# Writing out the layer and group loops of a Fourier operator, with the image split moved to other engines

### What does this kernel compute?

```python
x = coords @ fc0_w + fc0_b                       # lift: 3 -> 32 channels, 64 images of 64x64
x = transpose(x, (0, 3, 1, 2))
for sw, cw, cb in four layers:
    x_ft = rfft2(x, norm='ortho')                # spectral convolution on 20x20 modes
    out_ft[:, :, :20, :20] = einsum('bixy,ioxy->boxy', x_ft[:, :, :20, :20], sw)
    x1 = irfft2(out_ft, s=(64, 64), norm='ortho')
    x2 = einsum('bchw,oc->bohw', x, cw) + cb
    x = gelu(x1 + x2)
x = gelu(x @ fc1_w + fc1_b)                      # head: 32 -> 64 -> 1
h = (x @ fc2_w + fc2_b)[..., 0]                  # the operator part ends here
h = concatenate([h, txt], axis=1)                # token part, not touched by the change
h = h + attention(layernorm(h))                  # linear attention and an MLP
h = h + experts(h)                               # top 2 of 8 experts
```

### Which lines change?

- On all engines the loops over groups and layers are written out in Python, so that no engine jumps in the operator part; the group and the layer are constants.
- The copies `conv_hl` and `bias` go; the instructions read `conv_all[:, l]` and `bias_all[:, l]`.
- The images of the first group are loaded ahead of the weights' stores. GpSimd splits these in four parts, before the constants are ready, and makes the lift's weights once for all groups (in a buffer of their own).
- The images of later groups are split beside the head: at steps 22, 24, 26 and 28 of 32 ScalarE copies a part to the high half and VectorE subtracts the low half.
- The turns of the first quarter stand between the lift's chunks from the seventh on, instead of behind all sixteen.

```diff
-        lift_w = v_out[0:XK, 0, 0, :, :]...
+        lift_w = sb("lift_w", [XK, 2, GQ, 128], F16)
-        conv_hl = sb("conv_hl", [128, 2, 2, 128], F16)
-        bias = sb("bias", [128, 2], F32)
+        X_PARTS = 4
+        TURN_AT = 6
+        X_STEPS = (22, 24, 26, 28)
+        def x_part(t, part):
+            return t[:, PIX // X_PARTS * part:PIX // X_PARTS * (part + 1)]
 # SyncE
+            load_x(0)
             store_split(0)
...
             for l in range(1, LAYERS):
                 store_split(l)
-                if l == 1:
-                    load_x(0)
...
-                with sp.Fori(0, LAYERS) as l:
+                for l in range(LAYERS):
                     passes(g, l)
...
-            with sp.Fori(0, GROUPS - 1) as g:
+            for g in range(GROUPS - 1):
                 group(g)
 # GpSimd
-            def split_x(g):
-                pool.wait_ge(x_loaded, g * 48 + 48)
-                nc.gpsimd.tensor_copy(x_half, x_in)...
-                ... the lift's weights, 8 tensor_tensor ...
-                nc.gpsimd.tensor_tensor(x_half[64:XK, :], x_in[64:XK, :], x_half[64:XK, :], ALU.subtract)...
-            pool.wait_ge(consts_ready, 1)
-            split_x(0)
+            pool.wait_ge(x_loaded, 48)
+            for part in range(X_PARTS):
+                nc.gpsimd.tensor_copy(x_part(x_half, part), x_part(x_in, part)).then_inc(x_high, 1)
+            pool.wait_ge(x_high, X_PARTS)
+            for part in range(X_PARTS):
+                nc.gpsimd.tensor_tensor(x_part(x_half, part)[64:XK, :], ..., ALU.subtract).then_inc(x_low, 1)
+            pool.wait_ge(consts_ready, 1)
+            ... the lift's weights, 8 tensor_tensor, once ...
-            with pool.Fori(1, GROUPS) as g:
-                split_x(g)
 # ScalarE, head
+                    if next_x and n in X_STEPS:
+                        if n == X_STEPS[0]:
+                            act.wait_ge(x_loaded, g * 48 + 96)
+                        at = X_STEPS.index(n)
+                        nc.scalar.activation(x_part(x_half, at), x_part(x_in, at), ACT.Copy).then_inc(x_high, 1)
 # ScalarE, group (VectorE alike, with the odd turns)
-            with act.Fori(0, GROUPS) as g:
+            def group(g, last=False):
                 for n in range(CHUNKS):
...
-                for n in range(0, 8, 2):
-                    copy_turned(first_turn(g, 0, 0), n)
+                    m = n - TURN_AT - 1
+                    if 0 <= m < 8 and m % 2 == 0:
+                        copy_turned(first_turn(g, 0, 0), m)
...
-                with act.Fori(1, LAYERS - 1) as l:
+                for l in range(1, LAYERS - 1):
 # VectorE
-            def layer_consts_of(l, half):
-                nc.vector.tensor_copy(conv_hl[:, half, :, :], conv_all[:, bass.ds(l, 1), :, :]...)
-                nc.vector.tensor_copy(bias[:, half:half + 1], bias_all[:, bass.ds(l, 1)])
+                    if next_x and n in X_STEPS:
+                        at = X_STEPS.index(n)
+                        dve.wait_ge(x_high, g * X_PARTS + X_PARTS + at + 1)
+                        nc.vector.tensor_tensor(x_part(x_half, at)[64:XK, :], ..., ALU.subtract).then_inc(x_low, 1)
 # TensorE
-                pe.wait_ge(layer_consts, p * 2 + 2)
-                three(bank(banks + u), [conv_hl[:, half, s, :] ...
+                three(bank(banks + u), [conv_all[:, l, s, :] ...
-            with pe.Fori(0, GROUPS) as g:
+            for g in range(GROUPS):
...
-                pe.wait_ge(head_copied, g * 2 + FIRST)
-                for n in range(8):
-                    turn_at(g, 0, 0, n)
+                    if n == TURN_AT:
+                        pe.wait_ge(head_copied, g * 2 + FIRST)
+                    if 0 <= n - TURN_AT < 8:
+                        turn_at(g, 0, 0, n - TURN_AT)
...
-                with pe.Fori(1, LAYERS - 1) as l:
+                for l in range(1, LAYERS - 1):
```

More of the change, by code:

```diff
@@ L124, in build_operator @@
         v_out = sb("v_out", [128, 2, 2, KYB, HB * C], F16)
-        lift_w = v_out[0:XK, 0, 0, :, :].rearrange("p y n -> p (y n)").rearrange("p (s q n) -> p s q n", s=2, q=GQ)
+        lift_w = sb("lift_w", [XK, 2, GQ, 128], F16)
         act32 = sb("act32", [128, 3, 1024], F32)
@@ L174, in build_operator @@
         x_loaded = sem("x_loaded")
-        lift_step = sem("lift_step")
-        lift_ready = sem("lift_ready")
-        layer_consts = sem("layer_consts")
+        lift_set = sem("lift_set")
+        x_high = sem("x_high")
+        x_low = sem("x_low")
         pixels_turned = sem("pixels_turned")
@@ L226, in build_operator @@
         HCH = CHUNKS // 2
-        LIFT_STEPS = 2 * GQ + 1
+        X_PARTS = 4
+        TURN_AT = 6
+        X_STEPS = (22, 24, 26, 28)
         ALL_CH = CHUNKS + PASSES * HCH
@@ L361, in passes @@
                 wait_apart(sp, mix_made, (g * PASSES + l * 2) * KYS + FIRST, sp_passed)
-                src = split_weights[bass.ds(l, 1), :, :].rearrange("a p (k m o) -> (a p) k m o", k=KYS, o=C)
+                src = split_weights[l, :, :].rearrange("p (k m o) -> p k m o", k=KYS, o=C)
                 for n, at in enumerate((slice(0, 2), slice(2, KYS))):
@@ L428, in _ @@
-            pool.wait_ge(consts_ready, 1)
-            split_x(0)
+            pool.wait_ge(x_loaded, 48)
+            pool.sem_inc(pool_passed, 1)
+            for part in range(X_PARTS):
+                nc.gpsimd.tensor_copy(x_part(x_half, part), x_part(x_in, part)).then_inc(x_high, 1)
+            pool.wait_ge(x_high, X_PARTS)
+            for part in range(X_PARTS):
+                nc.gpsimd.tensor_tensor(x_part(x_half, part)[64:XK, :], x_part(x_in, part)[64:XK, :], x_part(x_half, part)[64:XK, :], ALU.subtract)\
+                    .then_inc(x_low, 1)
@@ new lines, in _ @@
+            pool.wait_ge(x_low, X_PARTS)
+            pool.sem_inc(pool_passed, 1)
+            pool.wait_ge(consts_ready, 1)
+            for s in range(2):
+                for q in range(GQ):
+                    nc.gpsimd.tensor_tensor(lift_w[:, s, q, :].rearrange("p (n b) -> p n b", b=QB),
+                                            lift_hl[:, s, :].unsqueeze(2).to_broadcast([XK, C, QB]),
+                                            places[0:XK, QB + QB * q:QB + QB * (q + 1)].unsqueeze(1).to_broadcast([XK, C, QB]),
+                                            ALU.mult).then_inc(lift_set, 1)
@@ L430, in _ @@
+            pool.wait_ge(lift_set, 2 * GQ)
             pool.wait_ge(w_stored[1], 16 * (LAYERS // 2))
             nc.gpsimd.memset(mixw[:, 3:5, :, :, :].rearrange("p k s x n -> p (k s x n)").bitcast(F32), 0.0).then_inc(w_zeroed, 1)
-            with pool.Fori(1, GROUPS) as g:
-                split_x(g)
         @block.scalar
@@ L499, in inverse @@
             def inverse(g, l, half, between=None):
-                act.wait_ge(layer_consts, (g * PASSES + l * 2 + half) * 2 + 2)
                 for n in range(HCH):
@@ L506, in inverse, with head @@
                         nc.scalar.activation(act_chunk(0, HCH * half + n), chunk_banks(n).rearrange("p (h w) -> p h w", w=S), ACT.Gelu,
-                                             bias=bias[:, half:half + 1]).then_inc(act_high_act, 1)
-                    activate(first_chunk(g, l, half), n, ACT.Gelu, bias[:, half:half + 1])
-            def head(g, part):
+                                             bias=bias_all[:, l:l + 1]).then_inc(act_high_act, 1)
+                    activate(first_chunk(g, l, half), n, ACT.Gelu, bias_all[:, l:l + 1])
+            def head(g, part, next_x):
                 first = g * STEPS_H
@@ L533, in _ @@
                         .then_inc(gelu_made, 1)
-                act.wait_ge(w_stored[0], 16 * (LAYERS // 2))
-                act.wait_ge(w_stored[1], 16 * (LAYERS // 2))
-                for n in range(0, 8, 2):
-                    copy_turned(first_turn(g, 0, 0), n)
+                    m = n - TURN_AT - 1
+                    if m == 0:
+                        act.wait_ge(w_stored[0], 16 * (LAYERS // 2))
+                        act.wait_ge(w_stored[1], 16 * (LAYERS // 2))
+                    if 0 <= m < 8 and m % 2 == 0:
+                        copy_turned(first_turn(g, 0, 0), m)
                 one_pass(g, 0, 0, None)
                 one_pass(g, 0, 1, (0, 0))
-                with act.Fori(1, LAYERS - 1) as l:
+                for l in range(1, LAYERS - 1):
                     one_pass(g, l, 0, (l - 1, 1))
@@ L544, in _ @@
                 one_pass(g, LAYERS - 1, 1, (LAYERS - 1, 0), last=True)
-                head(g, 0)
+                head(g, 0, False)
                 act.wait_ge(hidden_low, g * STEPS_H + 16)
                 inverse(g, LAYERS - 1, 1, lambda: head_copy(g, 0))
-                head(g, 1)
+                head(g, 1, not last)
                 head_copy(g, 1)
+            for g in range(GROUPS - 1):
+                group(g)
+            group(GROUPS - 1, last=True)
         @block.vector
@@ L609, in copy_turned @@
```

(26 more changed lines are left out.)

### What does the profiler show before the change?

The page is one execution under the profiler, slowest core; times in us unless marked ns, Lnnn a source line. Parts: engine busy times, 40 slices in busy tenths (PEclk is TensorE's granted clock), DMA queues, the critical chain, the costliest instruction groups (busy, mean ns, idle before and its releaser), DMA issues. The chain is left out here.

```text
span 3356.2 us, 99538 instructions
## 1 busy us (share of the span) xinstructions
PE 2496.2 (74%) x40740; PEld 1842.0 (55%) x40740; DVE 2054.3 (61%) x3430; ACT 1820.2 (54%) x2909; POOL 351.6 (10%) x318
## 2 busy tenths in 40 slices
PE   1887888788788868878887888888446656756665
PEld 0676775377676537667753766774234433443443
DVE  3665666756566676656667665666456566556655
ACT  2564656656565655556565655666224344434445
POOL 3000000200000020000002000000003223322324
PEclk9997988889898889989888998988658667767777
DMA  6455472326537242753623275452100000000000
GB/s 191 94 115 148 96 169 90 46 81 141 133 98 167 80 46 81 171 107 98 161 83 43 81 178 101 140 119 81 33 4 1 8 9 6 3 9 8 1 4 8
DMA packets 615062, 271.20 MB, mean 81 GB/s; under 512 B 441750, under 2 KB 608910, under 8 KB 609294
## 3 DMA queue, kind: packets, MB, share of 16 engines
q1 hardware_dynamic: 614606, 264.63, 33.2%
HBM read 170.78 MB, written 93.80 MB: 79 GB/s over the span
## 5 line engine op out<-in xcount | busy, mean ns | idle before, releaser
L731 PE MATMUL psum<-f_hl,pixT 128*128 128x40 f16 x8192 | 276.8, 187 | 153.5 <-DVE rows L622 72.8
L703 PE MATMUL psum<-act_hl,conv_hl 128*128 128x512 f16 x1536 | 379.6, 383 | 2.3 <-issue 2.3
L605 DVE TENSOR_TENSOR act_hl<-act,act_hl 128x1024 f16<-128x1024 f32 x256 | 313.7, 1225 | 77.0 <-ACT act L449 72.6
L731 PEld LDWEIGHTS psum<-f_hl,pixT 128*128 128x128 f16 x8192 | 253.1, 101 | 185.9 <-issue 90.4
L712 PE MATMUL psum<-ident,act_hl 128*128 128x128 f16 x4096 | 319.5, 232 | 20.1 <-DVE pixT L609 17.0
L622 DVE TENSOR_TENSOR rows<-psum,rows 128x320 f16<-128x320 f32 x512 | 231.0, 486 | 152.9 <-ACT rows L457 151.0
L457 ACT ACTIVATE rows<-psum 128x320 f16<-128x320 f32 x512 | 207.6, 449 | 204.3 <-PE psum L731 199.9
L1317 POOL TENSOR_TENSOR eg_hl<-eg,eg_hl 128x384 f16<-128x384 f32 x256 | 239.9, 938 | 657.7 <-ACT eg_hl L1357 655.5
L449 ACT ACTIVATE act<-psum,bias 128x1024 f32<-128x1024 f32 x256 | 274.4, 1111 | 60.2 <-PE psum L768 60.1
L655 DVE TENSOR_TENSOR v_out<-psum,v_out 128x512 f16<-128x512 f32 x320 | 206.2, 686 | 141.0 <-ACT v_out L497 140.9
L712 PEld LDWEIGHTS psum<-ident,act_hl 128*128 128x128 f16 x4096 | 261.9, 105 | 30.6 <-DVE pixT L609 23.2
(11 more groups left out here) (210 smaller groups left out, 4661.5 us busy)
## 6 DMA issues: line engine op xcount, KB each, us to landing
scratch_dram<-v_out SPq DMA_DIRECT2D x160, 512.0 KB, 4.1
v_rows<-scratch_dram SPq DMA_DIRECT2D x160, 512.0 KB
v_rows<-scratch_dram SPq DMA_DIRECT2D x160, 256.0 KB
mixw<-split_weights_dram SPq DMA_DIRECT2D x64, 240.0 KB, 5.9
mixw<-split_weights_dram SPq DMA_DIRECT2D x64, 160.0 KB, 5.1
act_hl<-in_sw_dram SPq DMA_DIRECT2D x4, 1600.0 KB, 9.0
v_rows<-in_x_dram SPq DMA_DIRECT2D x8, 768.0 KB, 13.1
split_weights_dram<-pixT SPq DMA_DIRECT2D x2, 1600.0 KB, 14.3
```

Source lines behind the costliest of these rows:

```text
L605: nc.vector.tensor_tensor(act_chunk(1, at), act_whole(n), act_chunk(0, at), ALU.subtract).then_inc(act_low, 1)
L703: last = nc.tensor.matmul(out, weights[a], data[b], start=start and n == 0, stop=stop and n == 2)
L731: last = nc.tensor.matmul(rows_bank(t)[:, TJ * j:TJ * (j + 1)], whole, f1_hl[:, s, :], start=s == 0, stop=s == 1)
```

### How fast was the old version?

| what | value |
|---|---|
| median of 3 runs | 3350.79 us (3349.7 to 3356.55) |
| the profiled execution | 3358.13 us, span 3356.2 us |
| TensorE matmul busy | 2496.2 us (74%) |
| VectorE busy | 2054.3 us (61%) |
| ScalarE busy | 1820.2 us (54%) |
| GpSimd busy | 351.6 us (10%) |
| mean granted TensorE clock | 0.84 of full speed |
| ScalarE activation, 128x1024 f32 (line 449) | 1111 ns each |
| VectorE subtraction, 128x1024 (line 605) | 1225 ns each |
| VectorE copy of a turn, 128x512 f32 (line 609) | 689 ns each |

### What did the forecast say?

The operator part, up to about 2400 us, was taken as one chain through TensorE, ScalarE and VectorE. Jumps 40 + 7, head 18, lift 16 and start 20 us sum to 101 us: 3250 us, 8 in 10 between 3210 and 3295.

### Faster or slower?

The edit saved 2.9% of the run time.

The kernel after takes 3255.98 us (median of 4, 3245.98 to 3271.16), the kernel before 3353.67 us beside it: a ratio of 0.9712, 95% interval 0.9665 to 0.9758. Its profiled execution has a span of 3261.7 us where that of before had 3356.2, 94.5 us less.

The account below looks back on a forecast made before the run.

Parts of the forecast that it names:

- Jumps of the layer loop: TensorE ahead of the row transform: eleven issue gaps, 45.5 us, go when loops are written out; counted as 40 us.
- the copies of the layers' weights and biases: Copies of layer constants on VectorE: they leave that engine, and nothing was counted for it.
- Jumps of the group loop: TensorE ahead of the lift: three issue gaps, 10.0 us, go when loops are written out; counted as 7 us.
- The head: Three group boundaries: VectorE no longer stands still beside GpSimd's image split; net 6 us each, 18 us gained.
- The gain: Head: ending VectorE's standstill beside GpSimd's subtraction (7.43 us) and cast (about 3 us) saves about 10.5 us per boundary.
- The price: Head, taken as ScalarE-paced: four ScalarE copies and four VectorE subtractions, near 1.1 and 1.2 us, add about 4.5 us.
- The lift: Interleaved turns add only about four 0.7 us VectorE copies to the lift: about 4 us per group, 16 us gained.
- The start: First lift, images loaded first: bound by VectorE's last weights at 52.0 us, not GpSimd's split; about 20 us gained.
- The other side: Whole kernel: instruction waits from fourfold code, ScalarE work lengthening the head, lower TensorE clock; near 3370 us, slower given 0.04.

### Why was the prediction right, and which of its terms were not?

The prediction was 3250 us, from a sum of 101 us; the kernel took 3255.98 us, and the traces of the two kernels differ by 94.5 us, of which the terms below make 93.0. The main cause is time that TensorE and VectorE stood idle or were held up and that the change took away, in three places: TensorE's stop after the layer loop's jump back (40.5 us), VectorE's standstill while GpSimd split the next images beside the head (32.2 us), and the lift's late start (22.9 us). Interleaving the turns with the lift cost 10.2 us. Two terms were mis-sized: the head brought 14.2 us more than forecast, the lift 26.2 us less. That the sum still came out only 8 us off is in part luck. The jump, the head and the lift were each tried by a run with that part alone put in or undone; the start and the group loop were not, and their terms are read from the traces.

- **Jumps of the layer loop, forecast 40 us: 40.5 us.** The size was right, the reading of the gaps was not. The prediction took eleven gaps of TensorE that end with issue, 45.5 us in all, for one of some 4.1 us at each turn of the loop. The loop turns back only once in each group, and the timeline shows two gaps there, at the jump from layer 1 to layer 2 (4.62 and 6.24 us in group 0, 44.2 us over the four groups), and no such pair elsewhere. Only TensorE's jump counts: with the loop written out on TensorE alone the stretch behind the jump fell by 42.6 us over the four groups and the time to 3319.6 us from 3355.6; with the loops of the other three engines written out instead it was 3354.4 us, a ratio of 0.9998 (0.9972 to 1.0024). That the copies of the layers' weights and biases leave VectorE is worth nothing that shows, as forecast: with the copies kept the stretch behind the jump fell as far, and the six other stretches from pass to pass are 4.5 us longer in the new kernel, all groups together.
- **Jumps of the group loop, forecast 7 us: 7.6 us.** TensorE's gap of about 3.3 us ahead of the lift is gone at three boundaries. No run undid this loop alone.
- **The head, forecast 18 us: 32.2 us.** The mechanism was right, both sizes were too cautious. The gain: the half of the head beside the split took 44.3 to 45.7 us where the last group's, with no split, took 31.5, so the split cost some 13.5 us each time and not the 10.5 that the prediction summed from two waits of TensorE. The price: four ScalarE copies (1.05 us each) and four VectorE subtractions (1.22 us) were to lengthen a head paced by ScalarE by 4.5 us; after the change the halves with them take 34.2 us on average and the half without 32.4, so they cost 1.8 us. In group 1's, TensorE is busy for 28.3 of 34 us and ScalarE for 28.7 with the copies: ScalarE had room, and the head wasn't paced by it. With the split put back on GpSimd, in four parts, in the new kernel these halves rose to 41 to 42 us and the time to 3278.1 us, which shows 22.8 of the 32.2 us; that the lift's weights are no longer remade there and the size of the parts make the other 9.4 together. So GpSimd's work itself stops VectorE: in the kernel before, VectorE's subtraction of 1.23 us took 8.60 us beside GpSimd's of 7.94 us, and its cast of 0.69 us took 4.09 beside GpSimd's of 4.03. Not all of GpSimd's work does: while it made the lift's weights, between the two, VectorE's subtractions took 1.30 to 1.32 us, and it was GpSimd's eight steps that took 6.73 us where they took 2.90 at the start. The Trainium skill, "SBUF — State Buffer", section "Who interferes with whom", has a VectorE instruction with two inputs in SBUF contend with a GpSimd instruction that reads SBUF, over a pair of ports that it calls an exclusive lock, and has the order of issue decide who blocks. This trace agrees: the 8.60 us subtraction has two inputs in SBUF and began 0.42 us after GpSimd's, which ended at 634.27 us, 1.08 us before VectorE's ended at 635.35.
- **The lift, forecast 16 us gained: 10.2 us lost.** The step that failed is that the turns' copies would only add their own 0.7 us each to VectorE's row of lift steps. Each turn needs the PSUM bank (a part of TensorE's result memory) of the turn two before, so it waits for a copy that stands behind lift steps on VectorE or ScalarE, and on TensorE the next lift chunk stands behind the turn. TensorE's lead over the other two engines is lost, and all three wait in turn: 1.81 us on TensorE, 1.34 us on ScalarE, 1.54 us on VectorE within 5 us of group 1. Lift and turns took 28.1 to 29.3 us in the four groups; with the turns put back behind the lift in the new kernel 25.2 to 25.3 us, less than the 25.6 to 26.4 of before.
- **The start, forecast 20 us: 22.9 us.** The bound was named rightly: VectorE finishes the last weights at 52.6 us and starts the lift at 52.55, where it started at 75.5. No run undid this part alone.
- **The other side did not come.** The fear was that four times the code would starve the engines, that the added ScalarE work would lengthen the head, and that a busier TensorE would get a lower clock, for some 3370 us. In the written-out kernel TensorE's gaps that end with issue sum to 10.2 us in the operator part, against 62.7 with loops. The head got shorter. And TensorE was busy for 76% of the span at a mean granted clock of 0.85, where it had been busy for 74% at 0.84.

### What carries over to other kernels?

A gap of TensorE that ends with issue has to be placed before it is priced: here all that counted stood behind one backward jump on the one engine with the most instructions, and writing out that loop alone was worth 36 us by the medians. An engine off the critical path can still stop one on it: VectorE's step times beside a GpSimd instruction, against the same steps elsewhere, show it. When two chains are interleaved in the engines' programs, follow who waits for whom around once; busy time alone promised a gain of 16 us where the ring lost 10.

### What did the runs show of the hardware?

- A backward jump cost TensorE not one gap but two (4.62 and 6.24 us in group 0, with six matmuls between them; 9.9 to 12.3 us a pair over the four groups), in a loop body of some 2060 matmuls and as many weight loads, while running on into the loop and out of it showed no such pair. The Trainium skill's "Runtime: NRT & Kernel Launch", section "Instruction fetch mechanics", says that prefetch is sequential and a taken branch beyond the current pages must fetch its target first. The place of the gaps agrees.
- The stretch behind the jump ran at a mean granted TensorE clock of 0.83 to 0.87 of full speed before the change, where TensorE had just stood idle, and 0.91, 0.94, 0.97 and 0.85 after it (means over a stretch, between the two levels of 1.2 and 2.4 GHz), so part of its 40.5 us may be clock; the runs don't separate the two. TensorE's busy time in these four stretches fell from 198.1 to 195.1 us, so an estimate of the clock's part is 3 us.
